# FP4 feed-forward and window attention on one core: rounding constant from ScalarE, scaling one chunk ahead, output gates multiplied into weights

**Trace summary.** The page is one execution under the profiler, slowest core; times in us unless marked ns, Lnnn a source line. Parts: engine busy times, 40 slices in busy tenths (PEclk is TensorE's granted clock), DMA queues, the critical chain, the costliest instruction groups (busy, mean ns, idle before and its releaser), DMA issues. The chain is left out here.

```text
span 1123.2 us, 16950 instructions
## 1 busy us (share of the span) xinstructions
PE 823.0 (73%) x5899; PEld 398.2 (35%) x5899; DVE 821.9 (73%) x2744; ACT 675.6 (60%) x1052; POOL 255.2 (23%) x159
## 2 busy tenths in 40 slices
PE   2755676677776778888899999997786666662585
PEld 1212232233322222222222225565564454541364
DVE  6789999998988644443223324534998999999896
ACT  7584545558475488889999983233666555540331
POOL 3135967666772000000000000001040010101000
PEclk7876998989899799989999999998887776775886
DMA  3000000000022614102000000000000000000000
GB/s 113 0 1 0 0 1 0 1 1 0 1 60 57 119 47 73 17 13 77 1 1 1 2 1 1 1 1 2 2 2 2 2 2 2 2 1 1 0 10 29
DMA packets 14283, 18.12 MB, mean 16 GB/s; under 512 B 1136, under 2 KB 13040, under 8 KB 13936
## 3 DMA queue, kind: packets, MB, share of 16 engines
q1 hardware_dynamic: 14192, 16.97, 6.3%
HBM read 12.47 MB, written 4.49 MB: 15 GB/s over the span
## 5 line engine op out<-in xcount | busy, mean ns | idle before, releaser
L1216 ACT ACTIVATE arena<-ps 128x1024 f32<-128x1024 f32 (+3 forms) x320 | 261.9, 920 | 49.6 <-PE ps L1278 33.3
L771 POOL TENSOR_TENSOR arena<-arena 128x1024 f32<-128x1024 f32 x64 | 152.0, 2375 | 79.5 <-DVE arena L459 58.7
L459 DVE TENSOR_TENSOR_SCAN arena<-ps,arena 128x512 f32<-128x512 f32 x128 | 155.0, 1252 | 5.8 <-ACT ps L550 5.5
L715 PE MATMUL ps<-arena,pack 128*128 128x512 f32 x256 | 133.3, 646 | 2.5 <-DVE arena L466 2.5
L1253 PE MATMUL ps<-arena 51*128 51x512 bf16 (+3 forms) x576 | 93.2, 361 | 25.2 <-ACT arena L1216 20.2
L550 ACT ACTIVATE ps<-arena 128x512 f32<-128x512 f32 x128 | 86.6, 689 | 36.9 <-DVE arena L459 36.6
L702 PE MATMUL ps<-arena 96*128 96x512 bf16 x128 | 42.7, 417 | 87.6 <-DVE arena L466 75.9
L1062 DVE TENSOR_TENSOR arena<-arena 128x256 f32<-128x256 f32 x128 | 51.6, 423 | 74.6 <-ACT arena L1216 73.1
L1278 PE MATMUL ps<-arena 128*32 128x512 f32 (+3 forms) x768 | 87.0, 525 | 5.8 <-DVE arena L1062 4.9
L536 ACT ACTIVATE arena<-ps 128x512 f32<-128x512 f32 x64 | 38.2, 597 | 73.2 <-PE ps L702 73.2
L466 DVE TENSOR_TENSOR arena<-arena,ps 128x1024 f32<-128x1024 f32 x64 | 78.2, 1222 | 3.7 <-PE ps L715 1.5
(11 more groups left out here) (330 smaller groups left out, 1626.3 us busy)
## 6 DMA issues: line engine op xcount, KB each, us to landing
arena<-k_parts_dram SPq DMA_DIRECT2D x48, 64.0 KB
arena<-q_parts_dram SPq DMA_DIRECT2D x36, 64.0 KB
pack<-in_pack_dram SPq DMA_DIRECT2D x1, 1600.0 KB, 16.8
q_parts_dram<-pack SPq DMA_DIRECT2D x4, 384.0 KB, 2.6
k_parts_dram<-pack SPq DMA_DIRECT2D x4, 384.0 KB, 3.4
pack<-in_pack_dram SPq DMA_DIRECT2D x1, 1238.5 KB, 6.2
out_dram<-x SPq DMA_DIRECT2D x4, 256.0 KB, 2.3
pack<-in_pack_dram SPq DMA_DIRECT2D x1, 833.5 KB, 4.4
```

The source lines that it names most:

```text
L459: v.tensor_tensor_scan(states[:, it % 2, hf, :], bank(DECAY_BANK + hf), inflow[:, it % 2, hf * TC:(hf + 1) * TC], first, ALU.mult, ALU.add ...
L715: i = pe.matmul(bank(SUM_BANK + hf), ident, read[:, it % 2, hf * TC:(hf + 1) * TC], start=False, stop=n == NST - 1)
L771: g.tensor_tensor(inflow[:, it % 2, :].rearrange("p (a t) -> p a t", a=2), du[:, :, c * TC:(c + 1) * TC], b_wide[:, it % 2, :].unsqueeze(1 ...
L1216: s.activation(probs[:, k % 4, :, q0:CH], b[:, :, q0:CH], ACT.Exp, scale=HD ** -0.5)\
```

**Timings so far.**

| what | value |
|---|---|
| median of 3 runs | 1126.94 us (1122.53 to 1127.81) |
| profiled execution | 1124.86 us, span 1123.2 us |
| VectorE busy, whole span | 821.9 us (73%) |
| VectorE busy, 860 to 900 / 900 to 940 / 940 to 980 us | 39.64 / 39.12 / 39.39 of 40 us |
| VectorE busy, 980 to 1000 us | 19.53 of 20 us |
| VectorE busy, 1060 to 1080 / 1080 to 1100 us | 19.35 / 19.40 of 20 us |
| ScalarE busy, 1060 to 1080 / 1080 to 1100 us | 2.63 / 9.81 of 20 us |
| first FP4 product pass of VectorE starts | 1056.77 us |
| longest idle time of ScalarE in the FP4 stage | 11.87 us, before the first turned tile of chunk 0 |

**Computes.**

```python
def fp4_quant_dequant(x):
    xb = x.reshape(shape[:-1] + (shape[-1] // BLOCK, BLOCK))
    scale = jnp.max(jnp.abs(xb), axis=-1, keepdims=True) / 6.0
    scale = jnp.maximum(scale, jnp.float32(1e-12))
    xn = xb / scale
    idx = jnp.searchsorted(_MID, jnp.abs(xn))
    q = _GRID[idx] * jnp.sign(xn) * scale      # grid 0, .5, 1, 1.5, 2, 3, 4, 6
    return q.reshape(shape)
def _L1_ffn_ref(x, w_gate, w_up, w_down):
    gate = fp4_linear(x, w_gate)
    y = fp4_linear(x, w_up)
    h = jax.nn.silu(gate) * y
    return fp4_linear(h, w_down)
...
    x = x + ga * _L1_attn_ref(h, ...)          # ends with out_sparse @ decoder
    h = _layernorm(x, axis=-1) * (1 + cb) + sb
    x = x + gb * _L1_ffn_ref(h, ...)
```

**Patch.** The quantisation of `mid` is split in two. `scale_mid` multiplies, takes the block maxima and scales by a negative reciprocal; it now runs one chunk ahead of `round_mid`. The rounding constant is no longer the masked exponent that VectorE made in two passes, but the magnitude times 2^22, written by ScalarE as bf16, of which a fused VectorE pass takes the maximum with a constant and adds it (and a second one subtracts it). The quantisation of the weights and of the input rows keeps its passes. The gate of the window output is multiplied once into `decoder`, that of the FP4 output into the turned `w_down` while VectorE takes it out of PSUM (ScalarE copied it before); each chunk's output is then one addition that reads PSUM. TensorE makes all four chunks' gate and up before the first `down`, with the turns of the last two input chunks in between.

```diff
 def window_vector(v, chain):
+    v.tensor_tensor(w("decoder"), w("decoder"), mod[:, 1, 2, :], ALU.mult).then_inc(sem("band_ready"), 1)
...
 def window_out(v, chain, b):
-    chain(v.tensor_tensor(d3, bank(6 + c % 2)..., mod[:, 1, 2, :].unsqueeze(1).to_broadcast([P, 4, C]), ALU.mult))
-    chain(v.tensor_tensor(x[:, rows, :], x[:, rows, :], d3, ALU.add))
+    chain(v.tensor_tensor(x[:, rows, :], bank(6 + c % 2).rearrange("p (t c) -> p t c", c=C), x[:, rows, :], ALU.add))
...
+def scale_mid(v, chain, c):
+    v.wait_ge(sem("gate_up_copied"), FQ * (c + 1))
+    chain(v.tensor_tensor(m, m, up[:, c % 2, :], ALU.mult))
+    chain(v.tensor_reduce(a, m3, AX.X, ALU.max, apply_absolute_value=True))
+    chain(v.tensor_scalar(s, a, -1.0 / 6.0, -1e-12, ALU.mult, ALU.min))
+    chain(v.reciprocal(r, s))
+    chain(v.tensor_scalar(r, r, 2.0 ** -22 - 1.0, None, ALU.mult))
+    v.tensor_tensor(m3, m3, r.unsqueeze(2).to_broadcast([P, MID_BLOCKS, FB]), ALU.mult)\
+        .then_inc(sem("mid_passes"), 1)
+def round_mid(v, chain, c):
+    t, s = grid_step[:, c % 2, :], scl[:, c % 2, 0:MID_BLOCKS]
+    v.wait_ge(sem("steps_ready"), c + 1)
+    chain(v.scalar_tensor_tensor(m, t, FINEST * GRID, m, ALU.max, ALU.add))
+    chain(v.scalar_tensor_tensor(m, t, FINEST * GRID, m, ALU.max, ALU.subtract))
+    v.tensor_tensor(m3, m3, s.unsqueeze(2).to_broadcast([P, MID_BLOCKS, FB]), ALU.mult)\
+        .then_inc(sem("mid_passes"), 1)
+    v.wait_ge(sem("mid_passes"), MID_ROUNDED[c])
+def steps_scalar(s, c):
+    s.wait_ge(sem("mid_passes"), MID_SCALED[c])
+    s.activation(grid_step[:, c % 2, :], m, ACT.Abs, scale=GRID).then_inc(sem("steps_ready"), 1)
...
 def fp4_vector(v, chain):
     fp4_input(v, chain, NCH - 1)
+    v.wait_ge(sem("w_turned"), 3)
+    chain(v.tensor_tensor(wd_T[:, :, :], bank(6, 3 * C).rearrange("p (j c) -> p j c", c=C),
+                          mod[:, 1, 5, :].unsqueeze(1).to_broadcast([P, 3, C]), ALU.mult))
+    scale_mid(v, chain, 0)
     for c in range(NCH):
-        chain(v.tensor_tensor(m, m, up[:, c % 2, :], ALU.mult))
-        quantise(v, chain, m, m, tmp[:, :], (amax, scl, inv)).then_inc(sem("mid_quantised"), 1)
+        if c + 1 < NCH:
+            scale_mid(v, chain, c + 1)
+        round_mid(v, chain, c)
         if c > 0:
             add_out(v, chain, c - 1)
     add_out(v, chain, NCH - 1)
 def add_out(v, chain, c):
-    chain(v.tensor_tensor(h[:, rows, :], bank(6 + c % 2)..., mod[:, 1, 5, :].unsqueeze(1).to_broadcast([P, 4, C]), ALU.mult))
-    v.tensor_tensor(x[:, rows, :], x[:, rows, :], h[:, rows, :], ALU.add).then_inc(sem("x_final"), 1)
+    v.tensor_tensor(x[:, rows, :], bank(6 + c % 2)..., x[:, rows, :], ALU.add).then_inc(sem("x_final"), 1)
...
 def fp4_scalar(s, chain):
-    gate_up_scalar(s, 0)
-    for c in range(NCH):
-        if c + 1 < NCH:
-            gate_up_scalar(s, c + 1)
+    for c in range(2):
+        gate_up_scalar(s, c)
+        turn_scalar(s, "e", c + 2, 1.0, at=E_BANK + c)
+    for c in range(2, NCH):
+        steps_scalar(s, c - 2)
+        gate_up_scalar(s, c)
+    for c in range(NCH):
         turn_mid(s, c)
         if c + 2 < NCH:
-            turn_scalar(s, "e", c + 2, 1.0, at=E_BANK + c % 2)
+            steps_scalar(s, c + 2)
...
 def fp4_tensor(pe):
-    gate_up(0)
-    for c in range(NCH):
-        if c + 1 < NCH:
-            gate_up(c + 1)
-        down(c)
-        if c + 2 < NCH:
-            turn_tensor(pe, "e", c + 2, at=E_BANK + c % 2)
+    for c in range(NCH):
+        gate_up(c)
+        if c < 2:
+            turn_tensor(pe, "e", c + 2, at=E_BANK + c)
+    for c in range(NCH):
+        down(c)
```

More of the change, by code:

```diff
@@ L1621, in window_vector @@
             v.wait_ge(sem("pack4_loaded"), 16)
-            v.memset(eps8[:, :], 1e-8).then_inc(sem("eps8_ready"), 1)
+            v.memset(eps8[:, :], 1e-8).then_inc(sem("band_ready"), 1)
             v.tensor_copy(bandb[:, :], w("band")).then_inc(sem("band_ready"), 1)
+            v.tensor_tensor(w("decoder"), w("decoder"), mod[:, 1, 2, :], ALU.mult).then_inc(sem("band_ready"), 1)
             layernorm_rows(v, chain, NCH - 1, hn)
@@ L1737, in window_out @@
                 rows = slice(4 * c, 4 * c + 4)
-                d3 = h[:, rows, :]
-                chain(v.tensor_tensor(d3, bank(6 + c % 2).rearrange("p (t c) -> p t c", c=C),
-                                      mod[:, 1, 2, :].unsqueeze(1).to_broadcast([P, 4, C]), ALU.mult))
-                chain(v.tensor_tensor(x[:, rows, :], x[:, rows, :], d3, ALU.add))
+                chain(v.tensor_tensor(x[:, rows, :], bank(6 + c % 2).rearrange("p (t c) -> p t c", c=C), x[:, rows, :], ALU.add))
                 layernorm_stats(v, c)
@@ L1811, in window_scalar @@
             copy_values(range(FIRST_VALUES // 2, FIRST_VALUES))
-            s.wait_ge(sem("eps8_ready"), 1)
+            s.wait_ge(sem("band_ready"), 3)
             def copy_near(b):
@@ L1903, in window_tensor @@
             values(range(FIRST_VALUES))
-            pe.wait_ge(sem("band_ready"), 1)
+            pe.wait_ge(sem("band_ready"), 3)
             pe.wait_ge(sem("norm_weights_made"), 1 + NH1)
@@ L2001, in adaln_layers_kernel @@
         up = F.take([2, 4 * FI])
-        tmp = F.take([4 * FI])
+        grid_step = F.take([2, 4 * FI], BF16)
         mid_T = F.take([2, 3 * P])
         amax = F.take([128])
-        scl = F.take([128])
+        scl = F.take([2, 128])
         inv = F.take([128])
@@ L2008, in adaln_layers_kernel @@
         FQ = 4
+        MID_BLOCKS = 4 * FI // FB
+        FINEST, GRID = 1.5, 2.0 ** 22
+        MID_SCALED, MID_ROUNDED = (1, 2, 4, 6), (3, 5, 7, 8)
         def quantise(v, chain, src, dst, t, scratch):
@@ L2026, in quantise @@
             return v.tensor_tensor(dst3, dst3, s.unsqueeze(2).to_broadcast([P, nb, FB]), ALU.mult)
+        def scale_mid(v, chain, c):
+            m = mid[:, FQ * c:FQ * (c + 1), :].rearrange("p t f -> p (t f)")
+            m3 = m.rearrange("p (b k) -> p b k", k=FB)
+            a, s, r = amax[:, 0:MID_BLOCKS], scl[:, c % 2, 0:MID_BLOCKS], inv[:, 0:MID_BLOCKS]
+            v.wait_ge(sem("gate_up_copied"), FQ * (c + 1))
[7 more added lines that the diff above has]
+        def round_mid(v, chain, c):
+            m = mid[:, FQ * c:FQ * (c + 1), :].rearrange("p t f -> p (t f)")
+            m3 = m.rearrange("p (b k) -> p b k", k=FB)
+            t, s = grid_step[:, c % 2, :], scl[:, c % 2, 0:MID_BLOCKS]
[6 more added lines that the diff above has]
+        def steps_scalar(s, c):
+            m = mid[:, FQ * c:FQ * (c + 1), :].rearrange("p t f -> p (t f)")
+            s.wait_ge(sem("mid_passes"), MID_SCALED[c])
+            s.activation(grid_step[:, c % 2, :], m, ACT.Abs, scale=GRID).then_inc(sem("steps_ready"), 1)
         w_scratch = [w("wmod0", 128 * k, 128 * (k + 1)) for k in range(3)]
@@ L2048, in fp4_vector @@
             fp4_input(v, chain, NCH - 1)
+            v.wait_ge(sem("w_turned"), 3)
+            chain(v.tensor_tensor(wd_T[:, :, :], bank(6, 3 * C).rearrange("p (j c) -> p j c", c=C),
+                                  mod[:, 1, 5, :].unsqueeze(1).to_broadcast([P, 3, C]), ALU.mult))
+            scale_mid(v, chain, 0)
             for c in range(NCH):
-                m = mid[:, FQ * c:FQ * (c + 1), :].rearrange("p t f -> p (t f)")
-                v.wait_ge(sem("gate_up_copied"), FQ * (c + 1))
-                chain(v.tensor_tensor(m, m, up[:, c % 2, :], ALU.mult))
-                quantise(v, chain, m, m, tmp[:, :], (amax, scl, inv)).then_inc(sem("mid_quantised"), 1)
-                v.wait_ge(sem("mid_quantised"), c + 1)
+                if c + 1 < NCH:
+                    scale_mid(v, chain, c + 1)
+                round_mid(v, chain, c)
                 if c > 0:
@@ L2061, in add_out @@
             rows = slice(4 * c, 4 * c + 4)
-            chain(v.tensor_tensor(h[:, rows, :], bank(6 + c % 2).rearrange("p (t c) -> p t c", c=C),
-                                  mod[:, 1, 5, :].unsqueeze(1).to_broadcast([P, 4, C]), ALU.mult))
-            v.tensor_tensor(x[:, rows, :], x[:, rows, :], h[:, rows, :], ALU.add).then_inc(sem("x_final"), 1)
+            v.tensor_tensor(x[:, rows, :], bank(6 + c % 2).rearrange("p (t c) -> p t c", c=C), x[:, rows, :],
+                            ALU.add).then_inc(sem("x_final"), 1)
         E_BANK = 4
         def fp4_scalar(s, chain):
-            for n in range(3):
+            for n in range(2):
                 s.wait_ge(sem("w_turned"), n + 1)
[L2071 to L2075, removed]
+                s.activation(wq_T[:, n * FI:(n + 1) * FI], bank(4 + n, FI), ACT.Copy).then_inc(sem("w_T_copied"), 1)
             turn_scalar(s, "e", 0, 1.0, at=E_BANK)
             turn_scalar(s, "e", 1, 1.0, at=E_BANK + 1)
-            gate_up_scalar(s, 0)
+            for c in range(2):
[4 more added lines that the diff above has]
+                gate_up_scalar(s, c)
             for c in range(NCH):
-                if c + 1 < NCH:
-                    gate_up_scalar(s, c + 1)
                 turn_mid(s, c)
                 if c + 2 < NCH:
```

(12 more changed lines are left out.)

**Forecast.** VectorE was taken to set the pace. Terms 7.4 + 2.1 - 0.55 - 1.5 + 2.8 + 3.3 - 0.3 = 13.3 us led from 1126.94 to about 1113.6 us; predicted 1113.5 us, range 1108.5 to 1118.5.

**Effect.** The edit saved 1.2% of the run time.

The changed kernel took 1113.52 us (median of 4 runs, 1109.69 to 1114.18) beside 1127.38 us of the kernel before: ratio 0.9876, 95% interval 0.985 to 0.9902. Timed again later, in 6 runs, it took 1108.99 us beside 1126.13 us: 0.9847 (0.9823 to 0.9872). The profiled execution took 1109.69 us, span 1108.1 us. The stages ahead of the window, which no kernel here changes, differ by some ten microseconds from execution to execution (their end lies between 771.4 and 782.0 us in the traces of this document), so traces are compared from the last layernorm ahead of the window (771.40 us before, 771.54 us after) to the end: 351.8 us before, 336.6 us after.

What follows compares the result with a forecast made beforehand.

Steps and rivals of the forecast that it cites:

- mask and scaling: FP4 chunks on VectorE: two passes of 893 and 894 ns leave, about 1.86 us per chunk with issue, 7.4 us for four.
- this would hide ScalarE's pass: FP4 chunks: ScalarE makes the constant, one pass per chunk, hidden because scaling runs a chunk ahead and ScalarE idles up to 11.87 us.
- The strongest danger: FP4 rounding: fused passes with a bf16 operand at half rate, eight passes adding 13 us, about 1131 us; slower given 0.02.
- The two passes and two output gates: FP4 chunks on VectorE: 7.4 us from mask and scaling, plus 0.7 us in each of two outputs before the last rounding.
- 5.8 net: Window outputs: 2.8 us from four gate passes, 3.3 us from faster additions, less 0.3 us for the gated decoder.
- The reason given: Window outputs: the addition took 1795 ns against 692 at best because GpSimd's 2.76 us normalisation runs beside it.
- the gain in each of three outputs: Window outputs: the addition reading PSUM gains 1.1 us more in three of four, 3.3 us.
- The tail: End of kernel: the last chunk queues about 1.5 us on TensorE, while the last output loses its 0.7 us gate.
- The queue: Last FP4 chunk on TensorE: roundings end about 5.7 us apart, a chunk takes 7.2 us, so it waits about 1.5 us.
- a reason for a shorter queue: Last FP4 chunk on TensorE: the wait of about 1.5 us would be less if the clock stays high.

**Why the prediction was right, and where its terms were off.**

**The main cause is the two passes per chunk that left VectorE, 7.4 of the 15.1 us by which the trace is shorter.** VectorE paced the FP4 chunks without waiting for another engine, so a pass that leaves is worth its full distance to the next one. The prediction put mask and scaling at 1.86 us per chunk, from 893 and 894 ns and issue. With those two passes put back into the changed kernel, in place of ScalarE's pass, and the order, the lead and the gates kept, VectorE's stretch from the gating of `w_down` to the last rounding grew from 45.93 to 53.37 us, by 7.44 us, and the kernel took 1118.05 us where the changed kernel took 1108.99 us beside it (0.9928 against 0.9847 of the kernel before).

**The lead, scaling each chunk one chunk before it is rounded, is what makes the pass on ScalarE free.** The prediction said that this would hide ScalarE's pass. It takes 1.38 us, and in the changed kernel VectorE never waits for it. With each chunk scaled right before it was rounded, VectorE waited 1.44 us in each, 5.8 us in all, and the trace grew by 5.5 us: most of the 7.4 us would have been lost. The times agree with that but don't show it by themselves: 0.9908 of the kernel before, with an interval that overlaps the changed kernel's. The Trainium skill, ScalarE: Activation LUTs, "Table sets: the hidden batching unit", says that abs is in every table set; the trace agrees for the set that is loaded here, as in this stage ScalarE loads a table once (1.28 us at 1044.88 us), ahead of its first silu, and none around the four passes.

**The strongest danger didn't come.** It was that a fused pass with a bf16 operand runs at half the rate, which would have ended at 1131 us (the prediction's own terms add up to 1130). It takes 1.62 us over 1,408 columns, as the plain pass does. The Trainium skill, Vector Engine (DVE) Microarchitecture Reference, "Points that are easy to get wrong", says that the fused form with two SBUF sources that aren't bf16 "halves throughput". The kernel before has such passes: 128 x 512 in float32 from two SBUF tiles at 747 ns, beside a plain pass of that size at 692 ns, and 128 x 128 (with an accumulator, both sources the same tile) at 285 ns, beside a plain one at 280 ns. The trace differs from the page, and the measurement decides.

**The FP4 chunks gained a little more than said.** The two passes and two output gates were to bring 8.8 us in the chunks; the stretch shrank by 9.6 us. Most of the rest, some 0.5 us, is where scaling ends: the next pass, which works on another chunk, no longer waits for the semaphore of the one in front, and starts 1.55 us behind it instead of 1.66.

**The window gained less in the profiled execution: 4.1 us, where the terms said 5.8 net.** The reason given was right. The addition of two SBUF tiles had taken 1.79 us in three of four outputs because GpSimd's 2.76 us pass ran beside it: with that pass cut to 0.35 us all four took 692 ns, and with one operand in PSUM all four take 692 ns beside the full pass. The Trainium skill, SBUF — State Buffer, "Who interferes with whom", says that a VectorE instruction with two SBUF inputs contends with a GpSimd instruction that reads SBUF, and one with at most one SBUF input, outside the two-port modes, doesn't; the trace agrees. The step that failed was to count the gain in each of three outputs alike. Behind the first one VectorE then waited 1.49 us for ScalarE's copy of the next batch's distances, which TensorE was still making at a clock of about 0.5 to 0.7, and only 0.24 us of 1.8 were left:

```profile
907.72 0.29 DVE L1668 TENSOR_TENSOR arena<-arena 128x128 f32<-128x128 f32 x1 [1.49 <-ACT arena L1819]
```

In another execution of the same kernel TensorE began 1.1 us sooner relative to VectorE, the wait was absent, and the stretch from the last layernorm ahead of the window to the gating of `w_down` was 2.7 us shorter, 1.6 of it in that batch. Of the six traces of kernels with the single addition this is the only one without the wait. With the window's gates and additions changed alone, and the FP4 stage left as it was, the kernel took 0.9958 of the time before.

**The tail came out the other way.** The prediction had the last chunk queue on TensorE for 1.5 us and spared 0.7 us for one output pass, 0.8 us longer in all; it was 2.1 us shorter. The queue was there, 1.04 us. What was mis-sized is the last product: 7.2 us was taken over from the kernel before, where TensorE had stood idle for 7.0 us ahead of it and showed a mean clock of 0.62 (0.50, the lower level of 1.2 GHz, over its first 5.0 us). Here it follows the chunk before directly, at a clock of 1.00, the upper of the two levels (2.4 GHz), and took 4.7 us. The prediction had named the clock, but as a reason for a shorter queue, and not for a shorter product. These two misses, window and tail, have opposite signs, which is part of why 1113.5 us was met so closely; the trace itself is 15.1 us shorter where 13.3 were summed. That the median came within 0.02 us is luck: the executions of the changed kernel ran from 1109.69 to 1114.18 us, and timed again its median was 1108.99 us.

**What stays open.** How far the tail's clock is a matter of the code, as no run held the code and changed only the idle time of TensorE: the last product ran at 1.00 in every kernel whose last two products stood within 0.4 us of each other, but with the FP4 code of before it took 7.2 us in one execution and 6.3 in another. The 9.1 us between the medians with and without the two passes is more than the 7.4 us that the traces give; the window's wait, which comes and goes by execution, can hold the rest, but a single trace of each kernel can't tell how often it came among the runs.

**What the change left behind.** A second pass with two SBUF inputs, the 128 x 512 product made after every other batch, runs beside GpSimd too: 2.52 us in three of four places, before and after the change, and 0.69 us with GpSimd's pass cut short. That is 5.5 us in all above its time without that pass, which the prediction, taken up with the addition alone, didn't see.

**What to carry to other kernels.**

On an engine without idle time a pass is worth its distance to the next one, and moving it to an idle engine keeps that worth only if something else stands between making its operand and using it: the lead of one chunk was worth 5.5 of 7.4 us. Where GpSimd runs beside VectorE, let a two-operand pass take one operand from PSUM, and look at every pass with two SBUF operands there, not only at the one that is being changed. Don't price the last product from a trace in which TensorE had been idle before it, and look, behind every pass that gets shorter, for the wait that was hidden there: the first window output gave back 1.5 of 1.8 us.

**What the runs showed of the hardware.**

Two VectorE passes of 1,408 columns with no wait between them start 1.55 us apart, with a wait on the one in front 1.66 us. A fused pass with a bf16 and a float32 operand takes 1.62 us, as a plain float32 one. An addition of two SBUF tiles beside a GpSimd pass ended 0.54 us behind the end of that pass and took 1.79 us in place of 0.69; with one operand in PSUM it took 0.69. A product of two SBUF tiles that started earlier in such a pass took 2.52 us, and ended 0.54 us behind it as well. The same 36 matmuls of the last chunk took 4.7 us at a granted clock of 1.00 and 7.2 us at 0.62.
